# Two edits in a float32 graph-attention kernel: where the probabilities are transposed on TensorE, and when VectorE forms the low parts of weights

## The chip, the cores and the metric

The kernel runs on one core of one Trainium2 chip. The metric is the device time of one execution in microseconds. TensorE (PE) does matmuls and transposes into PSUM, ScalarE (ACT), VectorE (DVE) and GpSimd (POOL) do the rest, and SyncE (SP) issues the DMAs. Each engine runs its own list of instructions in order, and semaphores tie the lists together.

## The reference, cut to what matters

Two layers of the same form run over 128 graphs of 64 nodes with 512 features, all float32:

```python
# per layer; b=128 graphs, n=64 nodes, e=512, h=16 heads, dh=32
qkv = (x @ Wqkv + bqkv).reshape(b, n, 3, h, dh)
q, k, v = ...                                   # (b, h, n, dh)
scores = einsum('bhnd,bhmd->bhnm', q, k) / sqrt(dh)
scores = where(adj + eye > 0, scores, finfo.min)
attn = softmax(scores)                          # over m
y = einsum('bhnm,bhmd->bhnd', attn, v) -> (b, n, e)
x = layernorm(x + y @ Wproj + bproj)
```

The kernel keeps float32 accuracy by splitting each operand into a high and a low part and multiplying three times (high by high, high by low, low by high).

## The kernel before, in words

The 8192 rows of x (tokens) are worked in 16 groups of 512 per layer, and each group in four tiles of 128 tokens, a "pair" of graphs. The whole program is 128 slots, (k, p) with k from 0 to 31 and p from 0 to 3, written out one after the other. Layer 1 is k 0 to 15, layer 2 is k 16 to 31. A slot does the attention of its own pair, its softmax, then the transposes, the attention product and the projection of the pair before it, and on TensorE also one part (round r) of the q and k products of the next group and one tile of its v products.

q and k products come in two kinds. The first two groups of a layer use plain products: `plain_product` (line 588), four of six 512-column matmuls, into PSUM banks acc 0 and acc 1. The other groups use a scheme with seven products of half size, `product` (line 559), each six 256-column matmuls: A11, A12, S3, S2, S1, S4 and A22. A11, S2, S1 and S4 add up in bank acc 0, and ScalarE copies it away after each of the four (`save_chain` steps 0 to 3, line 909 and 912). A12 goes to bank acc 3 (which the projection uses too), S3 and A22 to bank acc 1, where VectorE adds a saved partial sum (`add_diff`, line 1089, and `add_side`, line 1081, for acc 3). S4 waits for the copy of S1 (step 2), A22 for `add_diff(r, 1)`, which itself waits for that copy. The v products (`values`, line 615) go to bank acc 2, and ScalarE copies them to v_rows (`save_values`, line 923).

Order on TensorE in a seven-product slot: scores of this pair (line 647, 64 small matmuls into att), A11, A12, S3, S2, first half of v, transposes of the probabilities of the pair before (line 660, eight 128 by 128, into banks att 2 and 3), S1, second half of v, the attention product (line 677), S4, A22, projection (lines 701 and 706). The transposes wait for `probs_done` and, since att 2 and 3 hold the new scores, for `masked_done`, which VectorE gives when it has read them (line 1096). The attention product waits for `probsT_saved`, ScalarE's copy of the transposed probabilities (line 928).

Order on VectorE in a slot: masked scores (line 1096), row maximum (1102), subtraction (1104), `add_side`, the layer norm's last step of an earlier pair (1142), then, in ten slots, the low parts of four weight blocks (`split_pair`, line 1059, four instructions), `add_diff(r, 1)`, row sums, the low part of y, normalisation (1117), `add_diff(r, 0)`, transposes of the coming x (1047), and the residual with its statistics (1130 to 1136). The table LATE names the slots after which ScalarE makes the high parts of weights; VectorE makes the low parts in the slot behind: (0,1), (0,2), (1,1), (1,2), (14,1), (14,2), (16,3), (17,0), (17,1), (17,2), for the table's entries.

Order on ScalarE in a seven-product slot: step 0 of the chain, step 1, copy of the transposed probabilities, step 2, the exponentials (line 934, they wait for line 1104), high part of y (939), step 3, v copy, and in p = 3 the high parts of the next x between them.

In the last group (k = 31, `drained`) there are no products, and there the transposes already stand directly behind the scores, into acc 0 and 1.

Of the kernel before, what the change touches and what calls it, by code (L numbers as in the profile page):

```python
# [21 lines left out]
PAIRS = GROUP // P  # L22
# [5 lines left out]
ALL_PAIRS = 2 * LAYER_PAIRS  # L28
# [17 lines left out]
A11, A12, S2, S3, S1, S4, A22 = range(7)  # L46
# [14 lines left out]
def plain(group):  # L61
    return group % STAGES < PLAIN_GROUPS
# [38 lines left out]
def chained(r):  # L101

    return r - plain_rounds(r)
# [24 lines left out]
MIX_SLOT = (3, 2)  # L128
# [17 lines left out]
    return (p,), ()  # L146


def build(nc, x, adj, weights, out):
    ctx = ExitStack()  # L150
    with ctx:
# [132 lines left out]

        def drained(k):

            return k >= LAST

        def turned_banks(k):

            return acc[:, 0:2, :] if drained(k) else att[:, 2:4, :]

        def attended_banks(k):

            return acc[:, 0:2, 0:2 * P] if drained(k) else att[:, 0:2, 0:2 * P]
# [225 lines left out]
        def _(pe):  # L521
# [130 lines left out]
            def transpose_probs(pair, k):  # L652

                pe.wait_ge(probs_done, pair + 1)
                if not drained(k):

                    pe.wait_ge(masked_done, pair + 2)
                banks = turned_banks(k)
                for t in range(8):
                    last = nc.tensor.transpose(banks[:, t // 4, P * (t % 4):P * (t % 4 + 1)],  # L660
                                               probs[:, pair % 2, P * t:P * (t + 1)], ident[:])
                last.then_inc(probsT_ready, 1)

            def attend(pair, k):

                pe.wait_ge(v_saved, pair + 1)

                pe.wait_ge(probsT_saved, pair + 1).then_inc(attend_begun, 1)
                banks = attended_banks(k)

                for c in range(2):
                    for b in range(2):
                        for j in range(4):
                            t = 4 * c + j
                            for half in range(2):
                                nodes = slice(NODES * half, NODES * (half + 1))
                                last = nc.tensor.matmul(  # L677
                                    banks[DH * j:DH * (j + 1), half, P * c + NODES * b:P * c + NODES * (b + 1)],
                                    v_rows[nodes, pair % RING, b, DH * t:DH * (t + 1)],
                                    probsT[nodes, P * t + NODES * b:P * t + NODES * (b + 1)],  # L680
                                    start=True, stop=True)
                last.then_inc(yT_ready, 1)
# [27 lines left out]
            def mix_bias(layer, bank):  # L710

                pe.wait_ge(mix_done, KT * (layer + 1))
                nc.tensor.matmul(bank, ones[:], proj_raw(layer)[:, 0, :], start=True, stop=True).then_inc(bias_mixed, 1)
# [16 lines left out]
            def slot(k, p):  # L730
                pair = PAIRS * k + p
                r = round_of(k, p)
                within, behind = v_tiles(k, p)
                group = PAIRS * (k if k == LAST else k + 1)
                scores(k, p)
                if r is None:
                    transpose_probs(pair - 1, k)
                    attend(pair - 1, k)
                    for half in range(2 if within else 0):
                        values(group + within[0], half)  # L740
                elif plain(k + 1):
                    plain_product(r, 0, 0)
                    plain_product(r, 0, 1)
                    if within:
                        plain_product(r, 1, 0)
                        if pair > 0:
                            transpose_probs(pair - 1, k)
                        values(group + within[0], 0)
                        if pair > 0:
                            attend(pair - 1, k)  # L750
                        plain_product(r, 1, 1)
                        values(group + within[0], 1)
                    else:
                        plain_product(r, 1, 0, (0,))
                        transpose_probs(pair - 1, k)
                        plain_product(r, 1, 0, (1,))
                        plain_product(r, 1, 1, (0,))
                        attend(pair - 1, k)
                        plain_product(r, 1, 1, (1,))
                elif within:  # L760
                    for e in (A11, A12, S3, S2):
                        product(r, e)
                    values(group + within[0], 0)
                    transpose_probs(pair - 1, k)
                    if (k, p) == MIX_SLOT:

                        pe.wait_ge(side_done, chained(r) + 1)
                        mix_bias(1, acc[:, 3, :])
                    product(r, S1)
                    values(group + within[0], 1)  # L770
                    attend(pair - 1, k)
                    product(r, S4)
                    product(r, A22)
                else:
                    for e in (A11, A12, S2, S3):
                        product(r, e)
                    transpose_probs(pair - 1, k)
                    product(r, S1)
                    attend(pair - 1, k)
                    product(r, S4)  # L780
                    product(r, A22)
                if pair > 0:
                    project(pair - 1)
                for t in behind:
                    for half in range(2):
                        values(group + t, half)
# [20 lines left out]
        def _(act):  # L807
# [157 lines left out]
            def slot(k, p):  # L965
# [9 lines left out]
                def split_next(wanted, *blocks):  # L975
                    if wanted:
                        split_x(k + 2, [e for e in blocks if e in next_x])

                if (k, p) == (STAGES, 1):
                    for half in range(2):  # L980
                        split_proj(1, half)
# [4 lines left out]
                    split_next(p == 3, B21, T3, T2)  # L986
                for half in LATE_V.get((k, p), ()):
                    split_v(1, half)
                if pair > 0:
                    save_probsT(pair - 1, k)  # L990
                if seven:
                    save_chain(r, 2)
                if not drained(k):
                    exponentials(pair)
                if eight:
                    save_plain(r, 0)
                    split_next(p == 3, T1, T4, B11)
# [32 lines left out]
        def _(dve):  # L1030
# [182 lines left out]
            def slot(k, p):  # L1213
                pair = PAIRS * k + p
                r = round_of(k, p)
                within, _ = v_tiles(k, p)
                seven = r is not None and not plain(k + 1)
                shift_scores(pair)
                if (k, p) == (STAGES, 1):
                    for half in range(2):  # L1220
# [2 lines left out]
                    add_side(r)  # L1223
                if pair >= 2:
                    normalise(pair - 2)
                in_front = divmod(pair - 1, PAIRS)
                if in_front in LATE and in_front not in LOW_AT_ONCE:
                    split_pair(*LATE[in_front])
                if in_front == LAST_PLAIN[0]:
                    split_pair(*LAST_PLAIN[1])  # L1230
                if (k, p) in DVE_SUMS_WITHIN:
# [162 lines left out]
```

## Time and profile before

| what | value |
|---|---|
| median of three runs | 1785.18 us (1784.33 to 1786.08) |
| the profiled execution: its own time, its span | 1786.05 us, 1784.3 us |
| PE busy, share of the span | 1760.6 us, 99% |
| DVE busy | 1478.8 us, 83% |
| ACT busy | 889.0 us, 50% |
| POOL busy | 822.2 us, 46% |
| granted TensorE clock, mean | 0.996 |

The span is the time from the first to the last instruction of the profiled execution, and its own time is what that execution took by the same clock as the runs. Busy time of PE counts matmuls whose ends are modelled, so 99% says that PE is nearly always at work, not that it works at its peak. A slot lasts about 13.5 us.

### The profile page before, as it was taken

To read this page: it belongs to the slowest core of one execution; us is meant where nothing else is said; L and a number is where in the kernel's file an instruction comes from. 1 tells how busy PE (TensorE), PEld (TensorE's weight loads), DVE (VectorE), ACT (ScalarE), POOL (GpSimd) and SP (SyncE) were. 2 spreads that over 40 slices of the span, in tenths; PEclk is the share of its full clock that TensorE was granted. 3 is DMA by queue.
4 is the path that set the end of the run, shared out by engine and by line. 5 is a ranking of instruction groups with operands and counts; after the bars stand their busy time and mean duration, and the time that the engine had idled before them with its cause. 6 is when DMAs were issued, how large, how long until landed. Compare 5 with 4: busy or idle time off the path is not lost.

```text
span 1784.3 us, 58491 instructions
## 1 busy us (share of the span) xinstructions
PE 1760.6 (99%) x25664; PEld 1503.3 (84%) x25664; DVE 1478.8 (83%) x1973; ACT 889.0 (50%) x1689; POOL 822.2 (46%) x768
## 2 busy tenths in 40 slices
PE   9999999999999999999999999999999999999997
PEld 8788888888888888888778788888888888888885
DVE  5788988888888888888868988888888888888887
ACT  5455544554554455545445455555455544544533
POOL 1455544545544555542325454554445554445511
PEclk9999999999999999999999999999999999999999
DMA  9123222222212222123323122212222212222111
GB/s 220 42 61 90 61 61 67 64 70 61 51 53 67 61 73 61 42 62 91 96 72 96 50 61 73 61 44 60 67 61 67 62 37 66 71 63 61 43 49 43
DMA packets 124524, 118.63 MB, mean 66 GB/s; under 512 B 8816, under 2 KB 88688, under 8 KB 124272
## 3 DMA queue, kind: packets, MB, share of 16 engines
q1 hardware_dynamic: 123632, 113.85, 25.8%
q8 instruction: 203, 3.33, 0.8%
q10 hardware_dynamic: 640, 1.05, 0.3%
q14 instruction: 49, 0.40, 0.1%
HBM read 81.31 MB, written 33.55 MB: 64 GB/s over the span
## 4 chain that ended last, share of the span: by engine, by line
PE 93%; DVE 4%; issue 1%; ACT 1%; POOL 0%; POOLq 0%; DVEq 0%
PE acc L559 32%; PE acc L615 18%; PE acc L701 13%; PE acc L706 7%; PE att L660 6%; PE att L647 6%; PE att L677 5%; PE acc L588 5%; DVE wqk_lo L1059 1%; PE att L615 1%; PE acc L718 1%; DVE row_max L1102 0%; ACT probsT L928 0%; DVE probs L1096 0%; DVE x_res L1130 0%
## 5 line engine op out<-in xcount | busy, mean ns | idle before, releaser
L559 PE MATMUL acc<-x_hi,wqk_hi 128*128 128x256 f32 x1568 | 473.9, 302 | 6.3 <-DVE qk L1089 5.5
L559 PE MATMUL acc<-x_lo,wqk_hi 128*128 128x256 f32 x1568 | 443.1, 283 | 0.0
L559 PE MATMUL acc<-x_hi,wqk_lo 128*128 128x256 f32 x1568 | 441.2, 281 | 0.0
L1297 POOL TENSOR_TENSOR var_eps<-mean_var,epsilon 128x1 f32<-128x1 f32 x128 | 24.2, 189 | 844.2 <-DVE mean_var L1136 844.2
L909 ACT ACTIVATE partial<-acc,bias_qkv 128x256 f32<-128x256 f32 x336 | 159.0, 473 | 493.4 <-PE acc L559 493.4
L559 PEld LDWEIGHTS acc<-x_hi,wqk_hi 128*128 128x128 f32 x1568 | 296.2, 189 | 25.4 <-DVE wqk_lo L1059 6.1
L559 PEld LDWEIGHTS acc<-x_lo,wqk_hi 128*128 128x128 f32 x1568 | 295.1, 188 | 0.2 <-issue 0.2
L559 PEld LDWEIGHTS acc<-x_hi,wqk_lo 128*128 128x128 f32 x1568 | 295.1, 188 | 0.0
L928 ACT ACTIVATE probsT<-att 128x1024 f32<-128x1024 f32 x123 | 126.5, 1029 | 220.4 <-PE att L660 220.4
L1104 DVE TENSOR_TENSOR probs<-probs,row_max 128x1024 f32<-128x1024 f32 x128 | 206.1, 1610 | 4.4
L1110 DVE TENSOR_REDUCE row_sum<-probs 128x16 f32<-128x1024 f32 x128 | 156.0, 1219 | 61.7 <-ACT probs L934 61.4
L701 PE MATMUL acc<-wvp_hi,yT_hi 128*128 128x512 f32 x512 | 203.8, 398 | 0.7 <-ACT yT_hi L939 0.7
L701 PE MATMUL acc<-wvp_lo,yT_hi 128*128 128x512 f32 x512 | 204.1, 399 | 0.0
L1335 POOL TENSOR_TENSOR x_lo<-xT,x_hi 128x512 fp32r<-128x512 f32 x124 | 187.4, 1524 | 22.4 <-ACT x_hi L884 22.4
L615 PE MATMUL acc<-wvp_hi,x_hi 128*128 128x512 f32 x496 | 196.8, 397 | 0.0
L615 PE MATMUL acc<-wvp_lo,x_hi 128*128 128x512 f32 x496 | 196.2, 396 | 0.0
L615 PE MATMUL acc<-wvp_hi,x_lo 128*128 128x512 f32 x496 | 195.4, 394 | 0.0
L1290 POOL TENSOR_TENSOR x_res<-x_res,bias_out 128x512 f32<-128x512 f32 x128 | 194.0, 1516 | 0.0
L923 ACT ACTIVATE v_rows<-acc 64x256 f32<-64x256 f32 x496 | 186.4, 376 | 14.8 <-PE acc L615 10.6
L1335 POOL TENSOR_TENSOR x_lo<-x_in,x_hi 128x512 fp32r<-128x512 f32 x112 | 163.1, 1467 | 42.3 <-ACT x_hi L884 42.3
L1130 DVE TENSOR_TENSOR x_res<-acc,x_res 128x512 f32<-128x512 f32 x128 | 88.5, 691 | 105.6 <-PE acc L706 105.6
L1102 DVE TENSOR_REDUCE row_max<-probs 128x16 f32<-128x1024 f32 x128 | 156.2, 1220 | 4.4
(105 smaller groups left out, 3349.2 us busy)
## 6 DMA issues: line engine op xcount, KB each, us to landing
x_res<-in_x SPq DMA_DIRECT2D x64, 256.0 KB, 2.9
hidden<-x_res SPq DMA_DIRECT2D x64, 256.0 KB, 2.1
x_in<-hidden SPq DMA_DIRECT2D x64, 256.0 KB, 5.1
x_res<-hidden SPq DMA_DIRECT2D x64, 256.0 KB, 2.7
out<-x_res SPq DMA_DIRECT2D x64, 256.0 KB, 2.1
x_in<-in_x SPq DMA_DIRECT2D x60, 256.0 KB, 5.4
w_raw<-in_L_gnn_Wqkv SPq DMA_DIRECT2D x96, 64.0 KB, 2.1
w_raw<-in_L_gnn_Wqkv SPq DMA_DIRECT2D x16, 128.0 KB, 6.3
```

The source lines that it names most:

```text
L559: last = nc.tensor.matmul(bank, w[:, e, kk, P * j:P * (j + 1)], xs[:, e, kk, :], start=(e in (A11, A12, S3) and kk == 0 and i == 0), stop= ...
L615: last = nc.tensor.matmul(bank, xs[:, e, kk, P * (t % 2):P * (t % 2 + 1)], w[:, 2 * half + kk, 0:E], start=(half == 0 and kk == 0 and i == 0),
L701: nc.tensor.matmul(acc[:, 3, :], yT_hi[:, blk, :], w[:, blk, E:2 * E], start=(blk == 0 and i == 0), stop=False, skip_group_check=True)
L706: last = nc.tensor.matmul(acc[:, 3, :], yT_lo[:, blk, :], wvp_hi[:, blk, E:2 * E], start=False, stop=(blk == BLK - 1), skip_group_check=True)
L909: nc.scalar.activation(partial[:, step, :], chain_bank, ACT.Identity, bias=bias).then_inc(chain_saved, 1)
L923: last = nc.scalar.activation(dst, src, ACT.Copy)
L928: nc.scalar.activation(probsT[:].rearrange("t (b c) -> t b c", b=2), turned_banks(k), ACT.Copy).then_inc(probsT_saved, 1)
L1102: nc.vector.tensor_reduce(row_max[:], heads, AX_X, ALU.max).then_inc(max_done, 1)
L1104: nc.vector.tensor_tensor(heads, heads, by_head(row_max[:]), ALU.subtract).then_inc(shifted_done, 1)
L1110: nc.vector.tensor_reduce(row_sum[:], heads, AX_X, ALU.add).then_inc(sum_done, 1)
L1290: nc.gpsimd.tensor_tensor(x_res[:, pair % 4, :], x_res[:, pair % 4, :], bias_out[:, pair // LAYER_PAIRS, :], ALU.add).then_inc(x_res_done, 1)
L1335: nc.gpsimd.tensor_tensor(x_lo[:, e], x_source(e), x_hi[:, e].bitcast(F32), ALU.subtract).then_inc(x_lo_done, 1)
```

## The change

- `turned_banks`: outside the last group the transposed probabilities go to banks acc 1 and acc 2 in place of att 2 and att 3.
- The transposes stand directly behind the scores in every slot. They wait for `diff_done`, `plain_saved` and `v_saved`, so that acc 1 and acc 2 are free, in place of `masked_done`. The attention product takes over the wait for `masked_done`.
- Before the first product that writes acc 1 (S3, or the second plain product) TensorE waits for `probsT_saved`, the copy out of acc 1 and 2.
- The order of the products: S3 and S2 in every seven-product slot; where a slot has no v tile, the attention product goes ahead of S1; the plain slots have one order.
- ScalarE copies the transposed probabilities first in a slot, and computes the exponentials ahead of step 2 of the chain.
- VectorE makes the low parts of weights at the beginning of the slot, ahead of the masked scores.

```diff
+TILES_AHEAD = [PAIRS]
+for _slot in range(ALL_PAIRS):
+    TILES_AHEAD.append(TILES_AHEAD[-1] + sum(len(_tiles) for _tiles in v_tiles(_slot // PAIRS, _slot % PAIRS)))
...
-            return acc[:, 0:2, :] if drained(k) else att[:, 2:4, :]
+            return acc[:, 0:2, :] if drained(k) else acc[:, 1:3, :]
...
                 pe.wait_ge(probs_done, pair + 1)
                 if not drained(k):
-                    pe.wait_ge(masked_done, pair + 2)
+                    rounds = pair + 1 + PAIRS
+                    pe.wait_ge(diff_done, 2 * chained(rounds))
+                    pe.wait_ge(plain_saved, 2 * plain_rounds(rounds))
+                    pe.wait_ge(v_saved, TILES_AHEAD[pair + 1])
...
                 pe.wait_ge(probsT_saved, pair + 1).then_inc(attend_begun, 1)
+                if not drained(k):
+                    pe.wait_ge(masked_done, pair + 2)
...
                 scores(k, p)
+                if pair > 0:
+                    transpose_probs(pair - 1, k)
                 if r is None:
-                    transpose_probs(pair - 1, k)
                     attend(pair - 1, k)
...
                     plain_product(r, 0, 0)
+                    if pair > 0:
+                        pe.wait_ge(probsT_saved, pair)
                     plain_product(r, 0, 1)
+                    plain_product(r, 1, 0)
                     if within:
-                        plain_product(r, 1, 0)
-                        if pair > 0:
-                            transpose_probs(pair - 1, k)
                         values(group + within[0], 0)
-                        if pair > 0:
-                            attend(pair - 1, k)
-                        plain_product(r, 1, 1)
+                    if pair > 0:
+                        attend(pair - 1, k)
+                    plain_product(r, 1, 1)
+                    if within:
                         values(group + within[0], 1)
+                else:
+                    for e in (A11, A12):
+                        product(r, e)
+                    pe.wait_ge(probsT_saved, pair)
+                    for e in (S3, S2):
+                        product(r, e)
+                    if within:
+                        values(group + within[0], 0)
...
+                        product(r, S1)
+                        values(group + within[0], 1)
+                        attend(pair - 1, k)
                     else:
...
                         attend(pair - 1, k)
-                elif within:
-                    for e in (A11, A12, S3, S2):
-                        product(r, e)
-                    values(group + within[0], 0)
-                    transpose_probs(pair - 1, k)
...
-                else:
-                    for e in (A11, A12, S2, S3):
-                        product(r, e)
-                    transpose_probs(pair - 1, k)
-                    product(r, S1)
-                    attend(pair - 1, k)
+                        product(r, S1)
                     product(r, S4)
                     product(r, A22)
...
+                if pair > 0:
+                    save_probsT(pair - 1, k)            # ScalarE, first in the slot
                 if (k, p) == (STAGES, 1):
...
-                if pair > 0:
-                    save_probsT(pair - 1, k)
+                if not drained(k):
+                    exponentials(pair)
                 if seven:
                     save_chain(r, 2)
-                if not drained(k):
-                    exponentials(pair)
...
+                in_front = divmod(pair - 1, PAIRS)      # VectorE
+                if in_front in LATE and in_front not in LOW_AT_ONCE:
+                    split_pair(*LATE[in_front])
                 shift_scores(pair)
...
-                in_front = divmod(pair - 1, PAIRS)
-                if in_front in LATE and in_front not in LOW_AT_ONCE:
-                    split_pair(*LATE[in_front])
```

## Rows read from the trace of the kernel before

**Rows 1.** The page: PE's busy time, and two groups of instructions (busy us, mean ns).

```profile
PE 1760.6 (99%) x25664; PEld 1503.3 (84%) x25664; DVE 1478.8 (83%) x1973; ACT 889.0 (50%) x1689; POOL 822.2 (46%) x768
L559 PE MATMUL acc<-x_hi,wqk_lo 128*128 128x256 f32 x1568 | 441.2, 281 | 0.0
L909 ACT ACTIVATE partial<-acc,bias_qkv 128x256 f32<-128x256 f32 x336 | 159.0, 473 | 493.4 <-PE acc L559 493.4
```

**Rows 2.** The chain of waits over one ordinary slot, (5,1): start, length, what.

```profile
334.47 0.84 PE att L647 x53
335.31 3.06 PE acc L559 x24
338.38 1.41 PE acc L615 x6
339.79 0.87 PE att L660 x8
...
343.55 1.63 PE acc L559 x12
...
347.98 0.84 PE att L647 x53
```

**Rows 3.** The list of waits: total us, times, longest.

```profile
PEld acc L559 <- DVE wqk_lo L1059: 6.1, 3, 2.8
PE acc L588 <- POOL x_lo L1335: 1.3, 2, 1.1
PE acc L559 <- DVE x_res L1130: 0.7, 1, 0.7
PE att L677 <- ACT probsT L928: 1.5, 3, 0.5
```

**Rows 4.** The timeline of slot (1,2), PE's scores and VectorE: start, length, instruction.

```profile
127.11 0.91 PE L647 MATMUL att<-qk 32*64 32x64 f32 x64
129.22 1.19 DVE L1096 TENSOR_TENSOR probs<-att,mask_twice 128x1024 f32<-128x1024 f32 x1
...
131.70 2.09 DVE L1104 TENSOR_TENSOR probs<-probs,row_max 128x1024 f32<-128x1024 f32 x1
...
136.57 2.17 DVE L1059 TENSOR_TENSOR wqk_lo<-w_raw,wqk_hi 128x256 fp32r<-128x256 f32 x3
```

**Rows 5.** The same four low parts in slot (16,3), three of them.

```profile
967.47 1.09 DVE L1059 TENSOR_TENSOR wqk_lo<-w_raw,wqk_hi 128x256 fp32r<-128x256 f32 x3
```

**Rows 6.** Stretches: length, each engine's busy us, PEclk, DMA; the end of slot (17,2).

```profile
1015.80:1022.60 6.80, 6.09 (x17) 5.08 (x18) 3.95 (x7) 0.01 (x1) 0.00 (x0) 0.50 0.13 39
```

**Rows 7.** The timeline of slot (31,3), where transposes stand behind the scores.

```profile
1762.16 1.09 PE L660 MATMUL acc<-ident,probs 128*128 128x128 f32 x8
...
1763.29 1.02 ACT L928 ACTIVATE probsT<-acc 128x1024 f32<-128x1024 f32 x1 [3.12 <-PE acc L660]
...
1764.42 0.71 PEld L677 LDWEIGHTS acc<-probsT,v_rows 64*32 64x32 f32 x64 [1.41 <-issue]
...
1765.34 0.60 ACT L939 ACTIVATE yT_hi<-acc 128x512 fp32r<-128x512 f32 x1 [1.03 <-PE acc L677]
...
1765.99 0.19 PEld L701 LDWEIGHTS acc<-wvp_hi,yT_hi 128*128 128x128 f32 x1 [0.85 <-ACT yT_hi L939]
```

**Rows 8.** The timeline of slot (5,1): weight loads of A11 and S3, transposes, load of S1.

```profile
335.24 0.19 PEld L559 LDWEIGHTS acc<-x_hi,wqk_hi 128*128 128x128 f32 x1
...
336.66 0.19 PEld L559 LDWEIGHTS acc<-x_hi,wqk_hi 128*128 128x128 f32 x1
...
339.63 1.04 PE L660 MATMUL att<-ident,probs 128*128 128x128 f32 x8
...
340.39 0.19 PEld L559 LDWEIGHTS acc<-x_hi,wqk_hi 128*128 128x128 f32 x1
```

**Rows 9.** The chain of waits in slot (30,1), products A11, A12, S2 and S3.

```profile
1696.82 3.17 PE acc L559 x24
```

**Rows 10.** The timeline at the end of slot (15,2): the copy of the tile behind it.

```profile
904.73 1.55 ACT L923 ACTIVATE v_rows<-acc 64x256 f32<-64x256 f32 x4 [4.07 <-PE acc L615]
```

More of the change, by code:

```diff
@@ L751, in slot @@
-                        plain_product(r, 1, 1)
+                    if pair > 0:
+                        attend(pair - 1, k)
+                    plain_product(r, 1, 1)
+                    if within:
                         values(group + within[0], 1)
-                    else:
-                        plain_product(r, 1, 0, (0,))
-                        transpose_probs(pair - 1, k)
-                        plain_product(r, 1, 0, (1,))
-                        plain_product(r, 1, 1, (0,))
+                else:
[6 more added lines that the diff above has]
+                        values(group + within[0], 0)
+                        if (k, p) == MIX_SLOT:
+                            pe.wait_ge(side_done, chained(r) + 1)
+                            mix_bias(1, acc[:, 3, :])
+                        product(r, S1)
+                        values(group + within[0], 1)
+                        attend(pair - 1, k)
+                    else:
@@ L758, in slot @@
                         attend(pair - 1, k)
-                        plain_product(r, 1, 1, (1,))
-                elif within:
-                    for e in (A11, A12, S3, S2):
-                        product(r, e)
-                    values(group + within[0], 0)
-                    transpose_probs(pair - 1, k)
-                    if (k, p) == MIX_SLOT:
-                        pe.wait_ge(side_done, chained(r) + 1)
-                        mix_bias(1, acc[:, 3, :])
-                    product(r, S1)
-                    values(group + within[0], 1)
-                    attend(pair - 1, k)
-                    product(r, S4)
-                    product(r, A22)
-                else:
-                    for e in (A11, A12, S2, S3):
-                        product(r, e)
-                    transpose_probs(pair - 1, k)
-                    product(r, S1)
-                    attend(pair - 1, k)
+                        product(r, S1)
```

## The prediction

> **What bounds the kernel now.** I read the page first: PE is busy 99% of the span [rows 1], so almost nothing can be won by giving another engine less to do; only PE's own order and its few pauses count. The chain of waits over an ordinary slot says the same: from the scores of slot (5,1) at 334.47 to those of the next at 347.98 every piece is PE's, 13.51 us with no other engine in it [rows 2]. The reader is to see there that the transposes cost PE 0.87 us in the middle of the slot, that the four products A11, A12, S3, S2 take 3.06, and that S4 begins 9.08 us after the slot. About a hundred slots look like this one. Then I read the list of waits, for what PE waits elsewhere. It is little [rows 3]: 6.1 us in three waits for products behind VectorE's low parts of weights, the longest 2.8; 1.3 for the low parts of x, the longest 1.1; 0.7 for a residual; 1.5 in three waits for the copy of the transposed probabilities, in the slots of k = 30. Last I looked at the granted clock by stretches. It is 0.50 over 6.8 us at the end of slot (17,2), the lower level of 1.2 GHz [rows 6]; ahead of it PE stood still for the longest of those waits.
>
> So the change has two prices to weigh: what it does to a hundred ordinary slots, where 30 ns each are 3 us, and what it does to a handful of slots that stall.
>
> **The ordinary slot: transposes moved.** The eight transposes are the same work in either place: 0.87 us in the middle [rows 2]. Behind the scores the tile shape of the array changes from 32 rows to 128 in either order, so one such change goes with A11 or with the transposes. I cost the move itself at nothing; the bounds are 0.05 less to 0.05 more, half of the 0.11 by which an uncovered load showed up in a product (rows 9, below).
>
> What is new is the wait of S3 for the copy. I put it together from two places. Slot (31,3) has the new order already: transposes end at 1762.16 + 1.09 = 1763.25, ScalarE starts 0.04 later and needs 1.02, and a weight load that waits for ScalarE starts 0.05 behind its end (1765.34 + 0.60 = 1765.94, load at 1765.99) [rows 7]. So S3's load is free 0.04 + 1.02 + 0.05 = 1.11 after the last transpose. The ordinary slot gives the cover: the first load behind the transposes starts 0.28 before their end (339.63 + 1.04 = 340.67 against 340.39), and from A11's first load to S3's first load it is 336.66 - 335.24 = 1.42 [rows 8]. S3's load is wanted 1.42 - 0.28 = 1.14 after the last transpose. The wait is over 0.03 us before that: cost zero, with a cover of 0.03. In the plain slots six 512-column matmuls (1.41 for six of that width [rows 2]) take the place of twelve of 256, the same cover.
>
> ScalarE must be free at that moment. Its copies of the slot before are made under the 2.8 us of the projection, and the transposes end some 1.9 us into the slot, so it is. The other new waits of the transposes are for things done well before in an ordinary slot: VectorE's second `add_diff` and ScalarE's v copy both come under the projection. If the cover were gone, the loss is just the lateness: in slot (30,1), S2 waits for a copy, and the four products take 3.17 in place of 3.06 [rows 9, 2]. Bounds for the wait: 0 to 0.11 a slot.
>
> The exponentials now stand ahead of step 2. In an ordinary slot the subtraction ends some 5.5 us into the slot and the exponentials about 1.1 later, before S1 is done; nothing waits.
>
> **The stalled slots: low parts at the slot's begin.** Slot (1,2), from 127.11. VectorE begins its work at 129.3, because transposes of x and the residual came before. Its masked scores, maximum and subtraction take 1.23, 1.25 and 2.01 (from the starts 129.22 and 131.70, and 2.09 less the overlap) [rows 4], then come the two small steps and the low parts, which ended at 136.57 + 2.17 = 138.74; `add_diff` follows and A22 could start at about 139.1, when it was wanted at 127.11 + 9.08 + 0.8 = 137.0. That is a wait of some 2.2. The low parts cost 0.36 each where POOL is quiet (1.09 for three [rows 5]) and 0.72 to 1.5 here [rows 4]. At the slot's begin POOL is busy only for part of them: I take 1.8 for the four, between 1.45 and 3.6. Then: 129.3 + 1.8 + 4.5 = 135.6 for the subtraction's end. Now the new order on ScalarE counts: exponentials about 1.1 (as many elements as the copy of 1.02 [rows 7]), then step 2, 0.47 [rows 1], so S4 can start at 137.1, when it is wanted at 127.1 + 9.1 = 136.2. The next late thing is thus S4, by 0.9, and A22 behind it finds `add_diff` done. Saved: 2.2 - 0.9 = 1.3.
>
> Slot (17,2) is the same slot of layer 2, with the longest wait of 2.8; the new one, worked alike, is 1.1. Saved 1.7. Its stretch at the lower clock held 6.09 us of PE work [rows 6], which at 2.4 GHz takes half: 3.0 go back if the clock stays up. Slot (1,2) with its 2.2 us of waiting had no such stretch, so I expect that 1.1 has none. Together 4.7. The third wait of the 6.1 is about 1.1, in slot (17,0), where VectorE is not late; there the new chain ends in 0.8: saved 0.3. Sum of this part: 1.3 + 4.7 + 0.3 = 6.3 (bounds 1 and 8).
>
> The Trainium skill, "Trainium Architecture — The Big Picture", section "What this means for kernel authors", says that the port pair of VectorE and GpSimd is an exclusive lock and no split of bandwidth. The rows show longer instructions, 0.72 against 0.36 [rows 4, 5], whatever is behind them. By that rule a low part that meets POOL's add of the bias would wait it out, some 1.0 us more in each of three slots, and the sum would be 3 us poorer.
>
> **Waits that the transposes now cover.** In slot (15,0) the first plain product waits 1.1 for low parts of x, and in slot (16,0) 0.2 [rows 3]; in slot (3,0) A12 waits 0.7 for a residual. With 0.87 us of transposes in front, which need neither, 0.87 + 0.2 + 0.7 = 1.8 goes.
>
> **Waits that are new.** The transposes of slot (15,3) need the copy of the v tile whose product ran directly ahead of the scores. The copy starts at 904.73 as the scores start, and takes 1.55 [rows 10]; the scores take 0.84 [rows 2]. So the transposes are late by 1.55 - 0.84 + 0.11 = 0.8, and the wait sits in an instruction of its own, for which slot (31,3) shows 0.11 from ScalarE's end to the load (1764.31 to 1764.42) [rows 7]. Slot (0,1) has the same form, as slot (0,0) has no projection. Cost: 1.6. In the slots (30,0) to (30,2) S4 now stands directly behind S1 and waits for its copy: last matmul 0.28, start 0.04, copy 0.47, release 0.05, or 0.84 [rows 1, 7]. Gone there are 0.5 for the copy of the probabilities [rows 3] and 0.11 for S2 [rows 9]. Cost: 3 x 0.2 = 0.7 (rounded up). Sum: 2.3.
>
> **The sum.** 0 + 6.3 + 1.8 - 2.3 = 5.8 us less. The profiled execution took 1786.05 for a span of 1784.3; less 5.8 is 1780.25. It lies 0.87 above the median of the runs, 1785.18, from which I get 1779.4.
>
> **The rivals.**
> *A, the held load (slower).* Each of 122 slots pays for the new wait. A load that is held cannot be made ahead, and an uncovered load costs 0.11 [rows 2, 9]. 122 x 0.11 = 13.4, less the gains of 5.8: 1785.2 + 7.6 = 1792.8. It decides from 0.05 us a slot. For it: the cover is 0.03, less than a tenth of what precedes it. Against: all parts of that cover were measured in place, and in slot (30,1) the loss equalled the lateness. Chance 0.13. The Trainium skill, "TensorE: Matmul & The Clock Gate", section "Step-by-step: what each phase is for", says that PE's queue pulls weight loads ahead of running matmuls. By that rule a load behind a pending wait has to be ready some time earlier than its start, and this rival would be the outcome.
> *B, the cover is missed by a hair.* The wait for the copy is carried by an instruction of its own, 0.11 in place of 0.05 [rows 7]: late by 0.03 in 122 slots, 3.7 us. Net 2.1: 1783.1. Chance 0.14. For it: several waits meet at S3. Against: the load of rows 7 carried its wait itself.
> *C, the low parts do not win.* S4 behind the exponentials takes the place of A22 in full, or the clock falls again in slot (17,2), which keeps 2.9 to 4 us: 1782.5 to 1783.5. Chance 0.14. For it: VectorE has no slack in those slots, and its order is only permuted. Against: low parts that come before POOL's long run are cheaper.
> *D, the edits do nothing that can be seen.* PE is full and the permuted work is the same: 1785. It would need gains and new waits to cancel. Included in B and C's tails, 0.03.
>
> **How the numbers follow.** Forecast 0.56, at 1779.4, own range 1776 to 1782. A change of 0.2%, 3.6 us, is about what can be told from none here, so faster means below 1781.6. The forecast gives faster 0.53, and B and C together 0.07 of their tails: 0.60. Same: 0.03 of the forecast, 0.20 of B and C, 0.02 of D and 0.01 of A: 0.26, with the bound 1788.7. Slower: 0.14. The range reaches from 1775.5, where low parts run uncontended, up to 1787, over B, C and D; A is left out.
>
> **What would show it.** Right: ordinary slots still 13.51 in the chain of waits, with the transposes behind line 647 and no piece of line 928 in it; slot (17,2) near 14.6 and no stretch at 0.50 before the tail; line 923 in the chain at slots (0,1) and (15,3). Wrong: ACT line 928 as the releaser of line 559 in the list of waits some hundred times (A or B, by its length), or line 934 or 909 in the chain over more than slots (1,2), (17,0) and (17,2).

## The result and the profile after

The changed kernel takes 1774.17 us (median of 4 runs, 1773.18 to 1775.51), the kernel before 1784.76 beside it (1783.91 to 1786.08). The ratio is 0.9943, with a 95% interval of 0.9928 to 0.9957. So it is faster, by 10.6 us where I had forecast 5.8, and below the low end of my range, 1775.5. The profiled execution took 1775.51 for a span of 1773.7; before, the span was 1784.3. Executions of the kernel before are of two kinds: of the 31 that ran beside the experiments, 11 took 1783.8 to 1784.9 at a mean granted clock of 0.999, and 20 took 1786.0 to 1789.3 at 0.995 to 0.998, as the profiled one did (1786.05, 0.996), so the gain is some 3 us larger against the one kind than against the other.

PE's line of the page still says 99%:

```profile
PE 1753.1 (99%) x25664; PEld 1501.9 (85%) x25664; DVE 1470.9 (83%) x1973; ACT 894.6 (50%) x1689; POOL 807.7 (46%) x768
```

The busy time fell by 7.5 us with the same 25664 instructions [rows 1], so PE's work itself is cheaper, and not only its waits shorter. Some 3 of the 7.5 are the stretch at the lower clock, which is gone; the rest is in the ordinary slots. The chain of waits over slot (5,1) of the changed kernel shows where (start, length, what):

```profile
332.09 0.84 PE att L654 x53
332.93 1.02 PE acc L670 x8
333.95 2.87 PE acc L566 x24
336.82 1.39 PE acc L622 x6
338.21 0.71 PE acc L566 x6
338.93 1.40 PE acc L622 x6
...
345.55 0.49 PE att L654 x34
```

The slot is 345.55 - 332.09 = 13.46 us, before 13.51 [rows 2]. Transposes and the four products A11, A12, S3, S2 are 1.02 + 2.87 = 3.89, before 0.87 + 3.06 = 3.93: 0.04 less, as in the other ordinary slots, and no piece of ScalarE among them. The list of waits (total us, times, longest) of the changed kernel:

```profile
PE acc L566 <- ACT partial L917: 3.1, 4, 1.3
PE acc L670 <- ACT v_rows L931: 1.8, 2, 0.9
PEld acc L595 <- ACT probsT L936: 1.7, 10, 0.3
PE acc L714 <- issue: 1.1, 1, 1.1
```

The first three rows of [rows 3] have no successor: no wait for low parts of weights, of x, or for a residual is left. In their place stand waits for ScalarE's copies, smaller in sum. I cut both traces at the starts of the 128 scores and compared them slot by slot (us a slot; the last column is what I had predicted):

| slots | before | after | difference | predicted |
|---|---|---|---|---|
| ordinary, 102 | 13.50 | 13.46 | -3.8 in all | 0 |
| (1,2) | 15.79 | 13.46 | -2.3 | -1.3 |
| (17,2) | 19.13 | 13.46 | -5.7 | -4.7 |
| (17,0), (17,1), (0,2) | 42.89 | 42.36 | -0.5 | -0.3 |
| (15,0), (16,0), (3,0) | 41.45 | 39.10 | -2.4 | -1.8 |
| (0,1), (15,3) | 28.20 | 30.10 | +1.9 | +1.6 |
| (30,0) to (30,2) | 34.18 | 34.54 | +0.4 | +0.7 |
| (22,0) | 13.50 | 14.78 | +1.3 | 0 |
| start and all others | | | +0.6 | 0 |

That sums to the difference of the two spans, 10.6, but for rounding. What the prediction lacks is 3.8 us in ordinary slots, 2.2 in the slots of low parts and 0.6 under the covers; the other way go the pause of 1.3 and 0.6 at the start and elsewhere.

VectorE and GpSimd in slot (1,2) of the changed kernel, from the timeline (start, length, instruction):

```profile
130.16 0.39 DVE L1067 TENSOR_TENSOR wqk_lo<-w_sum,wqk_hi 128x256 fp32r<-128x256 f32 x1
130.47 1.09 DVE L1067 TENSOR_TENSOR wqk_lo<-w_raw,wqk_hi 128x256 fp32r<-128x256 f32 x3
...
131.27 1.45 POOL L1298 TENSOR_TENSOR x_res<-x_res,bias_out 128x512 f32<-128x512 f32 x1
...
132.68 1.29 POOL L1337 TENSOR_TENSOR x_in<-xT 128x512 f32<-128x512 f32 x1
132.73 1.22 DVE L1110 TENSOR_REDUCE row_max<-probs 128x16 f32<-128x1024 f32 x1
133.99 1.23 DVE L1112 TENSOR_TENSOR probs<-probs,row_max 128x1024 f32<-128x1024 f32 x1
134.06 2.33 POOL L1337 TENSOR_TENSOR x_in<-xT,x_in 128x512 f32<-128x512 f32 x1
```

The low parts take 1.40 us in all, where I had priced 1.8, and the subtraction 1.23, where I had kept 2.01 from [rows 4]. The reader is to see who begins first. Before, GpSimd had begun its sum of x at 131.42 when the subtraction was issued at 131.70, and the subtraction took 2.09. Here the subtraction begins 0.07 before GpSimd's second sum, and it is that sum that takes 2.33 us, where its neighbours take 1.3 to 1.5. Not every instruction of VectorE takes part: the row maximum begins 0.05 behind a sum of GpSimd's and neither is longer. In the whole trace of the kernel before, 99 row maxima began with at least 0.6 us of a GpSimd instruction still to run, and all took 1.22; the 56 subtractions that did so took 1.86 to 2.10, and the others 1.22 to 1.54.

### The profile page after: what moved, and what is told of

The parts are those of the page before. It is cut to its first block, busy times and chain, and to the rows that moved or that the text cites. A ratio compares the mean times of both kernels' runs of the same rounds, so it can differ in the third digit from the quotient of the medians.

```text
span 1773.7 us, 58702 instructions
## 1 busy us (share of the span) xinstructions
PE 1753.1 (99%) x25664; PEld 1501.9 (85%) x25664; DVE 1470.9 (83%) x1973; ACT 894.6 (50%) x1689; POOL 807.7 (46%) x768
## 4 chain that ended last, share of the span: by engine, by line
PE 98%; DVE 1%; ACT 1%; issue 0%; POOL 0%; POOLq 0%; DVEq 0%
PE acc L566 33%; PE acc L622 19%; PE acc L714 14%; PE acc L670 7%; PE acc L719 7%; PE att L654 6%; PE att L690 5%; PE acc L595 5%; PE acc L731 1%; PE att L622 1%; ACT probsT L936 0%; PE acc L690 0%; DVE wqk_lo L1067 0%; ACT v_rows L931 0%; DVE row_max L1110 0%
## 5 line engine op out<-in xcount | busy, mean ns | idle before, releaser
L566 PE MATMUL acc<-x_hi,wqk_hi 128*128 128x256 f32 x1568 | 462.3, 295 | 3.1 <-ACT partial L917 3.1
L936 ACT ACTIVATE probsT<-acc 128x1024 f32<-128x1024 f32 x128 | 131.7, 1029 | 363.9 <-PE acc L670 363.8
L1343 POOL TENSOR_TENSOR x_lo<-xT,x_hi 128x512 fp32r<-128x512 f32 x124 | 170.2, 1376 | 40.8 <-ACT x_hi L892 40.6
L942 ACT ACTIVATE probs<-probs 128x1024 f32<-128x1024 f32 x128 | 135.6, 1060 | 87.1 <-DVE probs L1112 87.0
```

What stands on the lines that cost most here:

```text
L566: last = nc.tensor.matmul(bank, w[:, e, kk, P * j:P * (j + 1)], xs[:, e, kk, :], start=(e in (A11, A12, S3) and kk == 0 and i == 0), stop= ...
L936: nc.scalar.activation(probsT[:].rearrange("t (b c) -> t b c", b=2), turned_banks(k), ACT.Copy).then_inc(probsT_saved, 1)
L942: nc.scalar.activation(probs[:, pair % 2, :], probs[:, pair % 2, :], ACT.Exp, scale=SCALE).then_inc(exp_done, 1)
L1343: nc.gpsimd.tensor_tensor(x_lo[:, e], x_source(e), x_hi[:, e].bitcast(F32), ALU.subtract).then_inc(x_lo_done, 1)
```

## The experiments

All times of one experiment stand beside runs of the kernel before on the same chip. Their medians: 1784.89 us for the first four kernels, 1787.57 for the next four, 1786.76 for the last three. Slot times are from the profiled execution of each.

**1 and 2. Each half alone.** In the first kernel the low parts go back, the transposes stay moved:

```
-                if in_front in LATE and in_front not in LOW_AT_ONCE:
-                    split_pair(*LATE[in_front])
                 shift_scores(pair)
...
                     normalise(pair - 2)
+                if in_front in LATE and in_front not in LOW_AT_ONCE:
+                    split_pair(*LATE[in_front])
```

> The changed kernel with the weights' low parts back behind the normalising of the previous slot, so only the half of the change that moves the transposes is left. If the two halves act apart as the slots of the two traces say: ordinary slots 13.46 us, the wait in slot (1,2) back (slot 15.8 instead of 13.5), that of slot (17,2) back at 2.8 us, with or without the 3 us of lower clock behind it; 1774.2 + 2.3 + 2.7 to 5.7 = 1779 to 1782 us. If the transposes' new place had itself taken the wait away (the low parts did nothing): no stall in the two slots and 1774 us.

The second is the kernel before with the same three lines moved up to `shift_scores`, and nothing else.

> The kernel before with only the low parts moved to the slot's begin. If the halves act apart: ordinary slots stay 13.50 us, the waits in slots (1,2) and (17,2) go (15.8 to 13.5 and 19.2 to 13.5), 8 us less than before, 1776.5 us. If the fourth chain product's wait for its subtraction had needed the exponentials' new place to vanish, a wait of 0.9 to 1.1 stays in both slots as I predicted: 1778.5 us. If the low parts' place matters only together with the transposes: 1784.8 us.

Measured: transposes alone 1782.33 us, ratio 0.9983 (0.9971 to 0.9994); low parts alone 1778.3, ratio 0.9952 (0.9937 to 0.9967). Transposes alone: ordinary slots 13.45, (1,2) 15.85 and (17,2) 16.39, so both stalls are back, this time without the lower clock. The profiled execution has besides two pauses of 2.1 and 2.3 us in slots (6,0) and (29,0), which experiment 8 is about; behind each the granted clock is 0.50 for 3.4 us, so the two slots take 17.3 and 17.5. Low parts alone: ordinary slots 13.51, (1,2) and (17,2) 13.50, with the exponentials and the transposes in their old place. The time of 1778.3 is, by chance, the one that I had given for the other theory, with a wait for S4; the slots decide, and the wait of 0.9 and 1.1 us that I had predicted for S4 is absent there too. In these two slots and the ordinary ones the halves act apart. In slot (17,0) they don't: it takes 14.57 before, 13.87 with the transposes alone, 14.52 with the low parts alone, and 14.84 with both.

**3. Where the 0.04 us come from.** In slots of seven products the transposes stand behind A11; S2 comes before S3 to keep the cover, and ScalarE copies A11 ahead of the transposed probabilities.

```
                     product(r, A11)
+                    transpose_probs(pair - 1, k)
                     product(r, A12)
+                    product(r, S2)
                     pe.wait_ge(probsT_saved, pair)
                     product(r, S3)
```

> The changed kernel, in its slots of seven products, with the transposes behind the first product instead of directly behind the scores (scores, A11, transposes, A12, S2, S3). Theory 1, the load behind the scores: the first weight load behind the 32-row matmuls is uncovered, and costs 0.11 us ahead of a product but 0.06 ahead of a transpose; then the ordinary slot goes back from 13.46 to 13.50 us, over some 104 slots 4 us, 1778 us. Theory 2, the gain came from somewhere else (the transposes' banks, or their old neighbours of 512 columns): the slot stays 13.46 and the time 1774 us, less up to 0.4 for slots (30,0) to (30,3).

Measured: 1778.35 us, ratio 0.9951 (0.9935 to 0.9968), ordinary slots 13.50. The chain of waits over its slot (5,1):

```profile
332.43 0.84 PE att L654 x53
333.27 0.91 PE acc L566 x6
334.18 0.87 PE acc L670 x8
335.06 2.15 PE acc L566 x18
```

0.91 + 0.87 + 2.15 = 3.93, the kernel before to the hundredth, in the new banks. The first instruction behind the 32-row scores is what costs: the first two loads are 0.11 us apart ahead of a product (335.24 to 335.35 in slot (5,1) of before) and 0.06 ahead of a transpose (332.86 to 332.92 in the changed kernel). The matmuls agree: in slot (5,1) of before the first two of A11 start 0.22 apart and the later ones 0.12, and the first two transposes of the changed kernel 0.16 and the later ones 0.11, so the excess is 0.10 and 0.05. Theory 1 holds.

**4. A later release (rival B).** The wait for the copy goes behind the other waits of S3, so that an instruction of its own carries it:

```
-                    pe.wait_ge(probsT_saved, pair)
...
                         pe.wait_ge(diff_done, 2 * s)
+                    pe.wait_ge(probsT_saved, r - PAIRS)
                     bank = diff_bank
```

> The changed kernel with the wait for the transposed copy put behind the other waits of product S3, so that an instruction of its own carries it and the held weight load starts some 0.11 us instead of 0.05 us after the copy ends. My rival B priced such a miss at 0.03 us in each of 104 slots: 1777 us, and ordinary slots of 13.49. The other theory: the load of a product may start up to about 0.17 us late without cost, as in the slots of plain products; then 13.46 and 1774.2 us.

> The changed kernel with the wait for the transposed copy in an instruction of its own, once more, since its first median (1773.2) lay 1 us under the changed kernel's. If the later release costs nothing and the difference is the spread and the pause of slot (22,0): 1773 to 1774.5 us, ordinary slots 13.45 to 13.47; if it costs 0.03 a slot as rival B said: 1777 us.

Measured: first 1773.22 us (ratio 0.9927, 0.9912 to 0.9941) and ordinary slots 13.467; again 1775.57 (0.9936, 0.9924 to 0.9949) and 13.486, where the changed kernel has 13.460 and, in experiment 7, 13.466. In both the held load starts 0.114 us behind the copy's end instead of 0.088, and product S3 takes 0.727 and 0.736 us instead of 0.720 (medians of 44 slots). These slot lengths are medians, and the first kernel's slots are of two lengths, 13.446 and 13.467; their mean, pauses and the like left out, is 13.459, no more than the changed kernel's 13.460. The second's is 13.481. So a miss by a hair costs nothing in one trace and 0.02 a slot, 2 us in all, in the other; the two medians of the whole kernel, 2.4 us apart, don't tell it from nothing.

**5. How near the edge the wait is.** The same wait one product earlier, ahead of A12.

```
                     product(r, A11)
                     pe.wait_ge(probsT_saved, pair)
                     for e in (A12, S3, S2):
```

> The changed kernel with the wait for the transposed copy one product earlier, ahead of A12 instead of S3, in the slots of seven products. The release comes 1.11 us after the last transpose. Theory 1, my cover of 0.03 us as the prediction had it: A12 would begin 0.71 us after the transposes, so every such slot grows by 0.4 us: 13.86, 104 slots, 1816 us. Theory 2, a held load may be late by 0.17 us for nothing (its matmul comes that much after it anyway): 0.23 a slot, 13.69, 1798 us. If the wait had no price at all: 1774 us.

Measured: 1846.57 us, ratio 1.0333 (1.0317 to 1.0349), ordinary slots 14.11. From the timeline of one of them:

```profile
329.66 1.02 ACT L935 ACTIVATE probsT<-acc 128x1024 f32<-128x1024 f32 x1 [1.26 <-PE acc L670]
...
330.74 0.19 PEld L566 LDWEIGHTS acc<-x_hi,wqk_hi 128*128 128x128 f32 x1 [0.61 <-ACT probsT L935]
```

The load starts as soon as it may, 0.05 behind the copy's end (median of 44 such slots), and had waited 0.61. In the changed kernel S3's load, one product later, starts 0.088 behind the copy's end (median of 44), so the release comes 0.04 before it: that is the cover, which I had put at 0.03. Both theories of my expectation were priced too low by a slip: I took the 0.71 of A11 from the transposes' end, but loads run 0.28 ahead of it [rows 8], so A12's is wanted 0.43 after that end, and 1.11 - 0.43 = 0.68 is what the numbers of the prediction give. The slot grew by 0.65: a wait that comes too late is paid nearly in full.

**6. Who holds the stall of slots (1,2) and (17,2).** The kernel before, with GpSimd's sums of x cut to one column:

```
-  tensor_tensor(x_source(e), x_source(left), x_source(right), ALU.subtract)
+  tensor_tensor(x_source(e)[:, 0, 0:1], x_source(left)[:, 0, 0:1], x_source(right)[:, 0, 0:1], ALU.subtract)
```

> The kernel before with GpSimd's sums of x (those of 128x512, 1.3 to 2.2 us each) cut to one column, which leaves that part of the computation out; the low parts stay where they were, behind the normalising. Theory 1, VectorE and GpSimd hold a common port in turn, whoever begins first, and the stall in slots (1,2) and (17,2) is this kernel's price for it: the subtraction there falls from 2.09 to 1.23 us, the low parts are ready before their product, slots (1,2) and (17,2) go from 15.8 and 19.1 to 13.5, and the kernel to about 1777 us, as with the low parts alone moved. Theory 2, it is VectorE's own queue and not the sums that makes the low parts late: the slots stay above 15 us and the kernel at 1784 us.

Measured: 1777.9 us, ratio 0.9952 (0.9936 to 0.9968), slots (1,2) and (17,2) 13.50 and 13.51. VectorE in its slot (1,2), with the low parts still behind the normalising:

```profile
131.87 1.25 DVE L1104 TENSOR_TENSOR probs<-probs,row_max 128x1024 f32<-128x1024 f32 x1
133.04 0.41 DVE L1081 TENSOR_TENSOR qk<-acc,partial 128x256 f32<-128x256 f32 x1
133.38 0.54 DVE L1142 TENSOR_SCALAR x_res<-x_res,mean_var,rstd 128x512 f32<-128x512 f32 x1
133.83 0.41 DVE L1059 TENSOR_TENSOR wqk_lo<-w_sum,wqk_hi 128x256 fp32r<-128x256 f32 x1
134.17 1.08 DVE L1059 TENSOR_TENSOR wqk_lo<-w_raw,wqk_hi 128x256 fp32r<-128x256 f32 x3
```

Against [rows 4] the subtraction is 1.25 for 2.09 and the four low parts 1.42 for 3.6. The low parts' place was never the trouble; that they ran against GpSimd was. As a by-product slot (3,2) fell from 15.11 to 14.37: it has the same meeting of a subtraction with a sum of x.

**7. Repairs.** Three of the waits left, each by a small edit: in slots (0,1) and (15,3) `plain_product(r, 0, 0)`, transposes, `plain_product(r, 1, 0)`, then the wait and the rest; in (30,0) to (30,2) the order A11, transposes, A12, S2, S3, S1, attend, S4; and the low parts due in (17,0) back behind the normalising.

> The changed kernel with three repairs where its trace shows a new or left wait: in slots (0,1) and (15,3) the transposes stand behind the first plain product with the third product as their cover (they waited 1.0 and 0.9 us there for the values' copy); in (30,0) to (30,2) the order is A11, transposes, A12, S2, S3, S1, attended, S4 (0.1 us each); and the low parts due in slot (17,0) stay behind the normalising (14.84 us with them at the begin, 13.87 with them behind). If each wait is what I read it to be: 0.97 + 1.0 + 0.9 + 0.3 = 3.2 us under the changed kernel, 1771 us. If the values' copy only meets the next product instead of the transposes, or the later copy of the probabilities pushes the exponentials onto the path, 1773 to 1774 us.

> The changed kernel once more, unchanged, beside the others: 1774.2 us as before, ordinary slots 13.46 us. The pause of 1.1 us in slot (22,0) that the first trace has: if it belongs to the change it is there again; if it is a matter of when a 16 KB packet of the instruction queue lands, it is gone or has moved, as the pauses of 2.1 to 2.3 us in slots (6,0) and (29,0) of other kernels of this study have.

Measured: 1771.97 us (ratio 0.9916, 0.9900 to 0.9931) beside 1774.43 of the unchanged edit (0.9928, 0.9915 to 0.9942). Slots (0,1) 15.11 to 14.11, (15,3) 14.98 to 14.13, (30,x) 0.07 to 0.09 less each; (17,0) only 14.84 to 14.59, a miss. In the kernel of experiment 1 that slot took 13.87, but there slot (16,3) too had its low parts behind the normalising. The next kernel does that, and moves two matmuls in slot (3,2):

```
-                        if (k, p) == MIX_SLOT:
-                            pe.wait_ge(side_done, chained(r) + 1)
-                            mix_bias(1, acc[:, 3, :])
                         product(r, S1)
                         values(group + within[0], 1)
+                        if (k, p) == MIX_SLOT:
+                            pe.wait_ge(side_done, chained(r) + 1)
+                            mix_bias(1, acc[:, 3, :])
```

> The kernel 'best' (1772.0 us) with two more repairs. The low parts due in slots (16,3) and (17,0) both stay behind the normalising: slot (17,0) took 14.59 us there with only its own put back, and 13.87 where both stood there; if that is what matters, 0.7 us less, if the phase of GpSimd's work was luck, nothing. In slot (3,2) the two mixing matmuls, which wait for the side product's sum behind a subtraction of 2.09 us, move behind the fourth chain input's product and the values: slot (3,2) from 15.11 to about 14.35 us. Together 1770.5 us; if VectorE then is late with the sums behind the mixed bias, 1771.5 or more.

Measured: 1770.46 us, ratio 0.9915 (0.9901 to 0.9928), slot (17,0) 13.87 and (3,2) 14.31. It has the lowest median of the study, 4 us below the changed kernel; by the ratio to the kernel before it can't be told from the kernel ahead of it (0.9915 and 0.9916), and the gain of 1.5 between the two is read from their slots. Its chain of waits over slot (3,2) is PE's alone again, the mixing at L730:

```profile
236.29 2.87 PE acc L570 x24
239.16 1.39 PE acc L626 x6
240.54 0.71 PE acc L570 x6
241.26 1.40 PE acc L626 x6
242.66 0.86 PE acc L730 x2
```

**8. The pause of slot (22,0).** The chain of waits of the changed kernel has a piece there in which PE waits for nothing that the profile shows:

```profile
1252.00 0.47 PE acc L714 x2
1252.46 1.06 issue
1253.52 1.67 PE acc L714 x6
```

Of the DMA queues one is called instruction (packets, MB, share of 16 engines). For 1250.95 to 1251.05 of the same trace it has

```profile
q8 instruction: 1, 0.02, 70.1%
```

One packet of 16 KB that starts at 1250.99 and takes 0.701 x 16 x 0.1 = 1.12 us, so it lands at 1252.11, and PE goes on 1.41 behind. The pauses of 2.1 and 2.3 us in experiment 1 and of 2.1 us in slot (6,0) of experiment 4 have the same form, going on 1.3 to 1.4 us behind the end of such a packet. In slot (22,0) a packet of 8 KB of another instruction queue lands as well, 0.9 before PE goes on; at the longer pauses there is none. The test moves PE's program by 20 turns, 40 matmuls with their loads:

```
-WARM_TURNS = 40
+WARM_TURNS = 60
```

> The changed kernel with 60 instead of 40 warming turns at its start, which moves every later TensorE instruction by 40 places in the program; nothing behind the start changes. Theory 1: the pause of 1.1 to 1.3 us in slot (22,0), seen in every kernel with the changed kernel's order on TensorE, is TensorE waiting for a 16 KB block of its program, asked for in time but landing among full DMA transfers, 1.3 to 1.4 us after its last packet; then the block's boundary falls elsewhere, slot (22,0) goes to 13.46 and the pause is gone or stands in another slot, again behind an instruction packet. Theory 2: the pause belongs to what slot (22,0) does; then it stays at 14.7 to 14.8. The start is up to 3 us later.

Measured: 1780.61 us, ratio 0.9963 (0.9949 to 0.9976); the first scores are 3.9 us later than in the changed kernel. Slot (22,0) is 13.46, and the pause stands in slot (26,0), 1.44 us behind the end of a packet (1470.90 + 1.12 = 1472.02):

```profile
1470.15 0.91 PE acc L566 x6
1471.06 2.39 issue
1473.46 0.87 PE acc L566 x6
1474.33 3.23 PE acc L714 x8
```

The eight matmuls behind it take 3.23 in place of 1.87, with a granted clock of 0.63 over 1473.4 to 1477.5 (1.00 for the first 1.0 of it, then 0.50); behind the pause of 1.06 in slot (22,0) it was 1.00. So it doesn't belong to the work of slot (22,0), but moves with the program's place. Seven of the thirteen profiles show such a pause, nine in all, each 1.3 to 1.5 us behind such a packet; that PE waits for the block which the packet brings is the likely reading, and no run tests it by itself. The place alone doesn't decide: the kernel of experiment 4 has the pause in slot (6,0) in its first profile and none in its second. Why this one fetch of some 204 is late stays open.

## Why the prediction was right and wrong

**Right.** The direction, and most mechanisms by name. The ordinary slot holds no wait for ScalarE: S3's held load starts on time, with a cover of 0.04 where I had 0.03. Rival A is refuted: in slot (5,1) and its like nothing is paid for the held load, and even the later release of experiment 4 costs 0 to 0.02, not 0.11. Rival B's mechanism does not occur in the changed kernel, because the wait that stands first in the code rides on the load itself; its price of 0.03 was too high. Its only trace is in the plain slots, where the load is 0.17 late in ten cases and the slot no longer. The stalls of slots (1,2) and (17,2) and the lower clock are gone. The covers gave 2.4 for 1.8, and the new waits cost 2.3 for 2.3, in which luck has a part, as 1.9 for 1.6 and 0.4 for 0.7 cancel: line 931 is in the list twice with 0.9, in slots (0,1) and (15,3), as named.

**Wrong, first step: the move valued at nothing.** I wrote bounds of 0.05 less to 0.05 more a slot around the row change behind the scores and took their middle. The true value, -0.04, lay inside, but the 102 ordinary slots turn it into 3.8 us, two thirds of the whole forecast, and my range for the kernel let only 3.9 be gained beyond it. Slot (31,3), which I used for the release, showed the price too: its first two loads of transposes behind the scores are 0.06 apart (1762.155 and 1762.215), and those of A11 0.11 [rows 8 has the slot]. I read the 0.11 and never looked up its counterpart. Experiment 3 gives the whole amount back.

**Wrong, second step: contention as an average.** For slots (1,2) and (17,2) I moved the low parts and kept the stretched subtraction of 2.01, as if GpSimd made VectorE slower wherever the two overlap. Then S4, behind the exponentials, came out 0.9 and 1.1 late. In slot (1,2) step 2 of the chain ends 136.22 + 0.45 = 136.67, so S4 could start 8.26 into the slot where I had 10.0. Of these 1.7 us the subtraction makes 0.8; the low parts make 0.4 (1.40 for 1.8), and VectorE's earlier begin 0.5 (130.16, or 1.70 into the slot, for 2.2). The runs show one engine after the other, for the instructions that meet. With VectorE's order shifted by 1.40 us, the subtraction begins just ahead of GpSimd's sum and takes 1.23, and the loss goes to GpSimd, which has time. The term was 6.3 and is 8.5, beyond its upper bound of 8. In it, the 3.0 us for the clock behind slot (17,2) were about right for this trace: the slot takes 19.13 before and 16.39 in experiment 1, which has the stall at the full clock. Experiment 6 shows the cause from the other side: without GpSimd's sums there is no stall in either slot, with VectorE's order as it was.

The Trainium skill, "Trainium Architecture — The Big Picture", section "What this means for kernel authors", calls the pair's port an exclusive lock. This case agrees, by 1.23 against 2.09 us for the same subtraction and 2.33 against 1.30 for a sum of the same form, with the limit that the row maximum takes 1.22 beside GpSimd as without it. I had used that rule to make the sum 3 us poorer, by letting the low parts lose each meeting; they began first (130.16, GpSimd's add of the bias 131.27) and it was GpSimd that waited.

The mechanism of S4 behind the exponentials is real, only in another slot than I had it. In slot (17,0), where I expected 0.3 less, the low parts meet GpSimd's low parts of x and take 3.05 for four. The chain of waits there, in the changed kernel:

```profile
972.49 3.05 DVE wqk_lo L1067 x4
...
977.96 1.53 DVE probs L1112
...
979.51 0.02 ACT probs L942
...
980.47 0.47 ACT partial L917
980.94 0.14 issue
981.08 1.67 PE acc L566 x12
```

Subtraction, exponentials, then the copy of step 2, and PE behind it: 0.27 more than before, and 0.97 more than with the low parts behind the normalising in (16,3) and (17,0), as experiments 1 and 7 show. The same edit wins 2.3 and 5.7 us in two slots and loses in a third.

The Trainium skill, "TensorE: Matmul & The Clock Gate", section "Step-by-step: what each phase is for", has weight loads pulled ahead of running matmuls, and I had drawn rival A from it. The traces agree on the lead, 0.114 us from load to matmul, but the price of using some of it up is small: with 0.088 left in experiment 4, product S3 is 0.007 to 0.016 longer and the slot 0 to 0.02.

**Not foreseen:** the pause of experiment 8, +1.3, and +0.6 spread over the start and the other slots.

## What to carry to other kernels

A bound of a few hundredths a slot, times a hundred slots, can be as large as any other term of the sum: look for its exact value in a slot that has the new neighbours, load against load, before anything else. Where two engines share a port, don't carry a stretched duration to the new place; look up which instructions meet at all, lay both timelines side by side and ask which of the two will begin first. Move work by slot rather than by rule, since the same move may win in one slot and lose in the next.

## What the runs showed of the hardware

- Behind the 32-row matmuls the first matmul of a 256-column product took 0.10 us more than the later ones, and the first 128-column transpose 0.05; moving the transposes there made the slot 0.04 shorter.
- VectorE and GpSimd served one after the other: a subtraction of 128x1024 took 1.23 us when it began 0.07 before GpSimd's sum of 128x512, and 2.09 when it began 0.28 behind one; the sum that came second took 2.33 instead of 1.30. Row maxima of the same size took 1.22 with GpSimd at work and without.
- PE stood still for 1.0 to 2.4 us nine times in seven profiles of this study and went on 1.3 to 1.5 us behind the landing of a 16 KB packet of the instruction queue; moving the program by 40 matmuls moved the pause from slot (22,0) to slot (26,0). Behind three of the four pauses over 2 us the granted clock was 0.50 for 3.4 us; behind the fourth and the shorter ones it stayed at 1.00.
- A wait put first in the code let a weight load start 0.05 us behind ScalarE's end; put behind other waits, 0.11. A load 0.03 us late for its matmul cost nothing in one trace and 0.02 us in another.
